# Gated delta-rule attention with a mixture-of-experts gate: the triangular inverse built from a matrix with -1 on its diagonal, and new step orders

**Profiler page.** One profiled execution on the slowest core, in us unless ns is written; L12 is line 12 of the kernel. 1 busy time (PEld: TensorE's weight loads), 2 busy tenths in 40 slices (PEclk: granted clock), 3 DMA queues, 4 the chain that ended last, 5 costly groups with the idle time before them and its releaser, 6 DMA issues.

```text
span 441.5 us, 11960 instructions; the slowest of 8 cores (433.9 to 441.5 us)
## 1 busy us (share of the span) xinstructions
PE 376.4 (85%) x4170; PEld 321.3 (73%) x4170; DVE 354.7 (80%) x932; ACT 332.9 (75%) x855; POOL 310.0 (70%) x340
## 2 busy tenths in 40 slices
PE   0133879799899999999999999999998999987774
PEld 0123667678798989888888888888886878875652
DVE  5618488879899999899989898989798989977433
ACT  1426556757989898988898989898986998976441
POOL 5284489664888888797988898889885856334211
PEclk9997798979999999999999999999998999999875
DMA  8939967856639493949295939484947000000000
GB/s 175 232 123 255 214 177 176 202 146 167 158 98 185 140 226 111 184 121 239 81 206 145 213 99 209 130 188 115 209 137 164 9 19 2 2 1 1 2 0 25
DMA packets 16986, 58.36 MB, mean 132 GB/s; under 512 B 1912, under 2 KB 6560, under 8 KB 12832
## 3 DMA queue, kind: packets, MB, share of 16 engines
q1 hardware_dynamic: 10144, 40.82, 31.2%
q0 software_dynamic: 6784, 16.78, 23.8%
HBM read 74.07 MB, written 0.29 MB: 168 GB/s over the span
## 4 chain that ended last, share of the span: by engine, by line
PE 54%; issue 15%; DVE 12%; DMA 4%; ACT 4%; POOL 2%; SPq 0%; ACTq 0%; DVEq 0%; POOLq 0%
PE b_shared L1480 9%; PE b_shared L1518 7%; PE b_shared L1504 6%; PE b_X L1682 4%; DMA x_other<-in_x 4%; PE b_shared L1492 4%; PE b_shared L1770 3%; DVE conv L1071 2%; PE b_shared L1734 2%; PE b_P L1670 2%; DVE neg_P L1150 2%; PE b_shared L1655 2%; PE b_s L1750 2%; PE b_shared L1646 1%; PE b_s L1716 1%
## 5 line engine op out<-in xcount | busy, mean ns | idle before, releaser
L1071 DVE SCALAR_TENSOR_TENSOR conv<-b_shared,conv_w,conv 128x255 f32<-128x255 f32 (+2 forms) x192 | 82.8, 472 | 19.6 <-ACT conv L829 19.2
L67 POOL TENSOR_TENSOR expert_lo<-weights_raw,expert_hi 128x512 f16<-128x512 f32 x64 | 73.8, 1157 | 6.5 <-DMA expert_hi<-in_wexp 6.2
L880 ACT CAST X_XT<-b_X 128x256 f16<-128x256 f32 x160 | 60.2, 384 | 8.3 <-PE b_X L1682 8.1
L67 POOL TENSOR_TENSOR front_w_lo<-weights_raw,front_w_hi 128x512 f16<-128x512 f32 x48 | 58.4, 1235 | 10.1 <-DMA out_w_hi<-in_wattn 9.8
L1150 DVE TENSOR_TENSOR neg_P<-b_P,level_masks 128x128 f16<-128x128 f32 x160 | 45.2, 282 | 15.9 <-PE b_P L1670 15.3
L1670 PE MATMUL b_P<-X_XT,A_hi 128*128 128x64 f16 x384 | 43.8, 196 | 5.0 <-ACT X_XT L880 2.7
L1682 PE MATMUL b_X<-neg_P,X_XT 128*128 128x64 f16 x320 | 39.3, 195 | 2.0 <-DVE neg_P L1150 1.7
L745 POOL TENSOR_TENSOR E_strict_beta<-E_incl_beta,identity_beta 128x512 f32<-128x512 f32 x16 | 20.3, 1269 | 29.1 <-DVE E_incl_beta L1105 29.1
L1682 PE MATMUL b_X<-X_XT,neg_P 128*128 128x64 f16 x320 | 39.0, 194 | 0.0
L1670 PEld LDWEIGHTS b_P<-X_XT,A_hi 128*128 128x128 f16 x384 | 30.2, 102 | 11.3 <-issue 4.3
L1480 PE MATMUL b_shared<-xT_hi,front_w_hi 128*128 128x256 f16 x128 | 26.8, 294 | 11.1 <-PEq L77 7.9
(11 more groups left out here) (281 smaller groups left out, 1410.0 us busy)
## 6 DMA issues: line engine op xcount, KB each, us to landing
weights_raw<-in_wattn SPq DMA_DIRECT2D x16, 1024.0 KB, 7.3
weights_raw<-in_wexp SPq DMA_DIRECT2D x16, 1024.0 KB, 9.6
expert_hi<-in_wexp POOLq DMA_DIRECT2D x16, 512.0 KB, 10.5
front_w_hi<-in_wattn POOLq DMA_DIRECT2D x16, 384.0 KB, 9.9
decay_rows<-decay_scratch SPq DMA_DIRECT2D x16, 256.0 KB, 7.4
out_w_hi<-in_wattn POOLq DMA_DIRECT2D x8, 256.0 KB, 13.4
x_other<-in_x SPq DMA_DIRECT2D x7, 256.0 KB, 12.3
small_inputs<-in_small SPq DMA_DIRECT2D x1, 265.0 KB, 3.1
```

The lines of the kernel that those rows point to most:

```text
L67: return g.tensor_tensor(S[lo][:, slot, here], S["raw"][:, raw % RAWS, cols], S[hi][:, slot, here], ALU.subtract)
L880: a.copy(grown(XX[x.q], ch, k), grown(b_X, ch, k)).then_inc(s_X[ch], 1)
L1071: ins = v.scalar_tensor_tensor(cv[:, m, old:], src, tap_weight(S, x.j, m, tap), cv[:, m, old:], ALU.mult, ALU.add)
```

**Old kernel.**

- device time, median of 3 runs: 443.89 us (443.08 to 444.22)
- the profiled execution: its own time: 443.65 us
- its span on the slowest core: 441.5 us (the eight cores: 433.9 to 441.5 us)
- PE (TensorE matmul) busy: 376.4 us, 85%
- DVE (VectorE) busy: 354.7 us, 80%
- ACT (ScalarE) busy: 332.9 us, 75%
- POOL (GpSimd) busy: 310.0 us, 70%
- mean granted TensorE clock, slowest core: 0.951
- chain that ended last, by engine: PE 54%, issue 15%, DVE 12%, DMA 4%, ACT 4%, POOL 2%

**Computes.**

```python
xn = layernorm(x)
# attention: 16 q/k heads, 32 v heads of 128, a causal conv with 4 taps, silu, l2norm of q and k
def step(state, inp):
    q_t, k_t, v_t, b_t, d_t = inp
    state = state * d_t[..., None, None]
    Sk = einsum('bhi,bhij->bhj', k_t, state)
    delta = (v_t - Sk) * b_t[..., None]
    state = state + einsum('bhi,bhj->bhij', k_t, delta)
    return state, einsum('bhi,bhij->bhj', q_t, state)
y = o * silu(z); y = y * rsqrt(mean(y * y) + 1e-6) * norm_w; s = y @ W_out.T
# experts: 8, top 2 of softmax(gelu(xn @ rw1) @ rw2), each gelu(xn @ w1 + b1) @ w2 + b2
out = x + s * silu(ffn(xn))
```

**Modification.** The triangular matrix A is now formed with the sign of -beta and with -1 on its diagonal: `matrix_A` and `matrix_M` multiply the similarities by decays that carry -beta, in one operation each; GpSimd's `unit_diagonal` writes -1 on the diagonal of A (before, `decays_strict` took the diagonal out of the decays). With that diagonal the residual needs no product with an identity any more, and the level-0 products, of full width and with the unit diagonal kept in `nP`, write X and its transpose without an identity seed in PSUM. The outputs are negative, so the last sums subtract. The squares of y are one ScalarE operation followed by a VectorE sum (before: four operations with accumulators); the floor of the l2 norm and the epsilon of the rms go to GpSimd. In the prologue the output weights are asked for later and their split is done in the main phase, and the rows of the first other image are asked for there. The stage lists of all engines are set anew; the one of GpSimd is shown, those of ScalarE, VectorE and TensorE are left out. In TensorE's list the stages start from another point of the step (at `out`), and `residual` of chunk 0, `tail_bias`, `state`, `own_router`, `own_logits`, `level_P` 3, 4 and 5 and `correct` of chunk 1 trade places with neighbours; VectorE's list is turned in the same way, so that most of its stages have a lag one higher.

```diff
...
+def other_rows(sp, A, S, i, NT):
+    rows = A["x"].rearrange("(n p) h -> p n h", p=P)[:, NT * (i + 1):NT * (i + 2), :]
+    sp.dma_start(S["xo"][i % PAIR][:], rows).then_inc(S["s_xo"][i % PAIR], 16)
...
             for n, to in (("cw", S["cw"]), ("b1", S["b1"])):
                 sp.dma_start(to[:], A[n]).then_inc(S["s_c2"], 16)
+            other_rows(sp, A, S, 0, NT)
             sp.dma_start(S["raw"][:, 2], A["wattn"][1]).then_inc(S["s_raw"][2], 16)
...
             rstd_of(slice(0, NT), 0)
+            g.dma_start(S["eh"][:, 0], A["wexp"][0]).then_inc(S["s_ehd"][0], 16)
+            g.dma_start(S["fh"][:, 1], A["wattn"][1][:, 0:FW]).then_inc(S["s_fhd"][1], 16)
             g.dma_start(S["oh"][:, 0:2], A["wattn"][0:2, :, FW:HW].rearrange("h p w -> p h w")).then_inc(S["s_ohd"], 16)
-            g.dma_start(S["eh"][:, 0], A["wexp"][0]).then_inc(S["s_ehd"][0], 16)
             g.memset(S["accf"][:], 0.0).then_inc(s_cst, 1)
             g.memset(S["acca"][:], 0.0).then_inc(s_cst, 1)
-            g.memset(S["nP"][:].rearrange("p k u t -> p (k u t)").bitcast(F32), 0.0).then_inc(s_cst, 1)
-            g.dma_start(S["fh"][:, 1], A["wattn"][1][:, 0:FW]).then_inc(S["s_fhd"][1], 16)
+            g.memset(S["nP"][:, 1:].rearrange("p k u t -> p (k u t)").bitcast(F32), 0.0).then_inc(s_cst, 1)
             pool.wait_ge(S["s_raw"][0], 16)
             pool.wait_ge(S["s_fhd"][0], 16)
-            pool.wait_ge(S["s_ohd"], 16)
-            for k in range(HPARTS):
+            for k in range(FRONT):
                 low_half(g, S, "head", 0, k).then_inc(S["s_hlo"], 1)
...
             v.tensor_copy(S["id16"][:].rearrange("p (n t) -> p n t", n=4), ident[:].unsqueeze(1).to_broadcast([P, 4, P]))
+            v.tensor_copy(S["nP"][:, 0], ident[:].unsqueeze(1).to_broadcast([P, 4, P]))
...
-            decay(v.tensor_scalar(S["ngin"][:], S["col"][:, :, 0:32], -1.0, None, ALU.mult))
+            decay(v.tensor_scalar(S["nbeta"][:], S["col"][:, :, 32:64], -1.0, None, ALU.mult))
...
             def other_x(x):
-                if x.j < NO:
-                    spare(sp, s_oT, x.j, PAIR)
-                    sp.dma_start(xo[x.q][:], A["x"].rearrange("(n p) h -> p n h", p=P)[:, NT * (x.j + 1):NT * (x.j + 2), :]) \
-                        .then_inc(s_xo[x.q], 16)
+                i = x.j + 1
+                if i < NO:
+                    spare(sp, s_oT, i, PAIR)
+                    other_rows(sp, A, S, i, NT)
...
             def entering(x):
                 spare(pool, s_E1b, x.j)
-                spare(pool, s_Eb, x.j)
                 for ch in range(2):
-                    b = S["col"][:].rearrange("p n w -> p (n w)")[:, ch * 64 + 32 + 2 * x.j:ch * 64 + 34 + 2 * x.j]
+                    b = S["nbeta"][:].rearrange("p n w -> p (n w)")[:, ch * 32 + 2 * x.j:ch * 32 + 2 * x.j + 2]
                     ins = g.tensor_tensor(four(Ib)[:, :, ch], ident[:].unsqueeze(1).to_broadcast([P, 2, P]),
                                           b.unsqueeze(2).to_broadcast([P, 2, P]), ALU.mult)
                 ins.then_inc(s_Ib, 1)
-            def decays_strict(x):
-                ready(pool, s_E1b, x.j)
-                spare(pool, s_A, x.j)
-                g.tensor_tensor(Eb[:], E1b[:], Ib[:], ALU.subtract).then_inc(s_Eb, 1)
+            def unit_diagonal(x):
+                ready(pool, s_A, x.j)
+                spare(pool, s_Ah, x.j)
+                g.affine_select(out=A1[:], in_=A32[:], pattern=[[0, 4], [1, P]], compare_op=ALU.not_equal, fill=-1.0, base=0,
+                                channel_multiplier=-1).then_inc(s_A1, 1)
             def unit(x):
                 ready(pool, s_ssq, x.j)
                 spare(pool, s_qkn, x.j)
-                g.tensor_tensor(rn[:], ssq[:], S["half"][:], ALU.pow).then_inc(s_rn, 1)
+                g.tensor_scalar(sfl[:], ssq[:], 1e-24, None, ALU.max).then_inc(s_sfl, 1)
+                ready(pool, s_sfl, x.j)
+                g.tensor_tensor(rn[:], sfl[:], S["half"][:], ALU.pow).then_inc(s_rn, 1)
...
-                g.tensor_tensor(Al[x.q][:], A32[:], Ah[x.q][:], ALU.subtract).then_inc(s_Al, 1)
+                g.tensor_tensor(Al[x.q][:], A1[:], Ah[x.q][:], ALU.subtract).then_inc(s_Al, 1)
...
+                g.tensor_scalar(yme[:], ysum[:], 1e-6, None, ALU.add).then_inc(s_yme, 1)
+                ready(pool, s_yme, x.j)
                 g.tensor_tensor(yr[:], yme[:], S["half"][:], ALU.pow).then_inc(s_yr, 1)
...
+            pool.wait_ge(S["s_ohd"], 16)
+            for k in range(FRONT, HPARTS):
+                low_half(g, S, "head", 0, k).then_inc(s_hlo, 1)
             def step(at_lag):
-                at_lag(3, weigh_k)
-                at_lag(3, A_lo)
-                at_lag(2, other_rstd)
-                at_lag(2, unit)
-                at_lag(5, rms)
-                at_lag(2, expert_lo, 1)
-                at_lag(5, y_unit)
-                at_lag(2, expert_lo, 2)
-                at_lag(1, head_lo, 0)
-                at_lag(2, expert_lo, 3)
                 at_lag(1, head_hi)
-                at_lag(1, head_lo, 1)
-                at_lag(1, head_lo, 2)
-                at_lag(2, decays_strict)
-                at_lag(1, entering)
-                at_lag(1, head_lo, 3)
-                at_lag(4, gated_1)
+                at_lag(1, other_rstd)
+                at_lag(1, unit)
+                at_lag(4, rms)
+                at_lag(1, expert_lo, 0)
                 at_lag(0, expert_hi)
-                at_lag(1, expert_lo, 0)
+                at_lag(1, expert_lo, 1)
+                at_lag(2, A_lo)
+                at_lag(4, y_unit)
+                at_lag(1, expert_lo, 2)
+                at_lag(1, expert_lo, 3)
+                at_lag(0, head_lo, 0)
+                at_lag(0, head_lo, 1)
+                at_lag(0, head_lo, 2)
+                at_lag(0, entering)
+                at_lag(1, weigh_k)
+                at_lag(1, unit_diagonal)
+                at_lag(3, gated_1)
+                at_lag(0, head_lo, 3)
...
-                ready(act, s_A, x.j)
+                ready(act, s_A1, x.j)
                 spare(act, s_rs[1], x.j, PAIR)
-                a.copy(Ah[x.q][:], A32[:]).then_inc(s_Ah, 1)
+                a.copy(Ah[x.q][:], A1[:]).then_inc(s_Ah, 1)
...
-                for n in range(4):
-                    ins = a.activation(ysq[:, n, :], y[x.q][:, n // 2, n % 2, :], ACT.Square, accum_out=ysum[:, n:n + 1])
-                ins.then_inc(s_ysq, 1)
+                a.activation(ysq[:], y[x.q][:].rearrange("p c v t -> p (c v) t"), ACT.Square, scale=P ** -0.5).then_inc(s_ysq, 1)
...
-                v.tensor_reduce(ssq[:], sq[:], AX_X, ALU.add).then_inc(s_ssum, 1)
-            def norms_floor(x):
-                ready(dve, s_ssum, x.j)
-                v.tensor_scalar(ssq[:], ssq[:], 1e-24, None, ALU.max).then_inc(s_ssq, 1)
+                v.tensor_reduce(ssq[:], sq[:], AX_X, ALU.add).then_inc(s_ssq, 1)
...
             def decays(x):
                 ready(dve, s_Ib, x.j)
+                spare(dve, s_A, x.j)
                 spare(dve, s_M, x.j)
                 spare(dve, s_kw, x.j)
-                spare(dve, s_Eb, x.j)
                 dve.wait_ge(s_dbc[x.q], 16 * (x.j // PAIR + 1))
                 v.tensor_tensor_scan(E1b[:].rearrange("p u t -> p (u t)"), dbc[x.q][:].rearrange("p v t -> p (v t)"),
                                      Ib[:].rearrange("p u t -> p (u t)"), 0.0, ALU.mult, ALU.add).then_inc(s_E1b, 1)
             def matrix_A(x):
                 ready(dve, s_kk, x.j)
-                ready(dve, s_Eb, x.j)
-                spare(dve, s_Ah, x.j)
-                spare(dve, s_Al, x.j)
+                ready(dve, s_E1b, x.j)
+                spare(dve, s_A1, x.j)
                 if x.j:
                     dve.wait_ge(s_nP[0], (x.j - 1) * NLEV + 1)
                     dve.wait_ge(s_nP[1], (x.j - 1) * NLEV + 1)
-                for w in range(2):
-                    ins = v.tensor_tensor(four(A32)[:, w], sims[:, :, 0, :], four(Eb)[:, w], ALU.mult)
-                ins.then_inc(s_A, 1)
+                both = sims[:, :, 0, :].unsqueeze(1).to_broadcast([P, 2, 2, P])
+                v.tensor_tensor(four(A32), both, four(E1b), ALU.mult).then_inc(s_A, 1)
             def matrix_M(x):
                 ready(dve, s_E1b, x.j)
                 spare(dve, s_o[0], x.j, PAIR)
                 spare(dve, s_o[1], x.j, PAIR)
-                for w in range(2):
-                    ins = v.tensor_tensor(four(M32[x.q])[:, w], sims[:, :, 1, :], four(E1b)[:, w], ALU.mult)
-                ins.then_inc(s_M, 1)
+                both = sims[:, :, 1, :].unsqueeze(1).to_broadcast([P, 2, 2, P])
+                v.tensor_tensor(four(M32[x.q]), both, four(E1b), ALU.mult).then_inc(s_M, 1)
...
-                v.tensor_tensor(new, src, mk.unsqueeze(1).to_broadcast(wide), ALU.mult).then_inc(s_nP[ch], 1)
+                mk = mk.unsqueeze(1).to_broadcast(wide)
+                if k == 0:
+                    v.copy_predicated(new, mk.bitcast(mybir.dt.uint16), src).then_inc(s_nP[ch], 1)
```

(187 more changed lines are left out.)

117 lines of the change are left out of this document (6 added, 111 removed).

**After the run.** The edit cost 8.7% of the run time.

The changed kernel takes 481.88 us (median of 4 runs, 481.09 to 483.53) against 443.57 us: a ratio of 1.087, 95% interval 1.084 to 1.090. It is 38 us slower.

The account below looks back on a forecast made before the run. The prediction took TensorE's own work to bound the middle and GpSimd's wait and splits the start: 443.9 - 7 (TensorE) - 4 (prologue) - 2 (first steps) - 1 (end) = 430 us, range 421 to 440.

Parts of the forecast that it names:

- GpSimd's load: Whole kernel: stays near present; 1.27 us strict-decay subtraction becomes a diagonal fill of like size, two tiny operations are added.
- TensorE sets the pace in the middle: Middle of the run: TensorE busy 24.62 of 25 us, VectorE 22.73; only TensorE's own work counts there.
- The saving of 0.43 us a step on TensorE, from fewer matmul columns: Head steps: dropped seeds and identity products, less wider level-0 products, leave 0.43 us a step, 7 us in 16 steps.
- 4 us from the earlier end of the prologue: Prologue: without the 9.81 us output-weight wait and one split, up to 5 us come off; 4 counted.
- 2 us from the first steps: Conv chain and first steps: other images' rows asked for earlier, VectorE partly waiting for them; 2 us gained.
- 1 us at the end, from the shorter squares: End of the kernel: shorter squares should gain 1 us.
- The strongest way to the other side: Diagonal fill ahead of A's half-precision copy: 1.27 us on the path in all 16 steps, giving 450 us; slower 0.07.

**Why the prediction was wrong.**

The forecast was 430 us (421 to 440), as the sum of a saving on TensorE, an earlier start and a shorter end. The kernel took 481.88 us.

**The main cause.** VectorE's decay scan, which reads two operands from SBUF, is held while GpSimd runs operations from SBUF back to back: in a step of the changed kernel it took 4.49 us and ended 1.09 us after the last of them, where it takes 1.21 us alone. The new order of GpSimd puts three weight splits without a gap where the scan comes. The scan took 3.63 us on average instead of 1.52 us, 33.6 us more in 16 steps. It stands ahead of the masking operations in VectorE's list, so TensorE waited 36.3 us for these, and after an idle stretch of 2.4 us in a step its granted clock was 0.50 for over 3 us. In the first 90 us three more operations of VectorE were held in the same way: a subtraction took 5.47 us and two normalizations 7.40 and 8.49 us. With the stage that waits for the scan moved ahead of the three splits, and nothing else changed, the scans took 1.28 us, the wait for the masks fell to 5.2 us and the kernel took 459.3 us; with waits of GpSimd for the operations of the start as well, and no other change, it took 445.8 us. These gaps took back 36 of the 38 us.

The Trainium skill, page "SBUF — State Buffer", section "Who interferes with whom", states that VectorE and GpSimd share one pair of ports under an exclusive lock, and that a VectorE instruction with two SBUF inputs, or a copy or tensor_scalar in a 2-port mode, contends with a GpSimd instruction that reads SBUF. The traces agree: scan and normalization were held, while the conv operations of VectorE, with one of their two tensors in PSUM, kept their 0.47 us in both kernels. The page gives the hold as one whole instruction of the other engine; here the measurement differs, as it lasted over a run of them (GpSimd's splits take 1.15 us each, and one normalization, 0.41 us alone, took 8.49 us beside seven operations of GpSimd).

**The step that failed.** The prediction compared GpSimd's load, found it nearly unchanged, and put the new order of GpSimd's list at nothing, without a reason. The load was nearly unchanged indeed (303 us busy against 310). What had changed is where its gaps lie. Before, a subtraction that waited for the scan stood behind two splits, and GpSimd stood still for 1.17 us just when the scan ran; this wait looked like waste and was what let the scan run. What was put at nothing came to 33.6 us of longer scans, and with the held operations of the start to 36 us of time.

**That TensorE sets the pace in the middle.** This was true before (24.62 of 25 us busy), and false after the change (22.32 of 25 us), since it now waited for what stood behind VectorE's held scan.

**The saving of 0.43 us a step on TensorE, from fewer matmul columns.** Something of this size is there, but it shows only once the hold is gone and the clock is kept. With the gaps, on a core whose clock was 1.00, three steps in the late middle took 62.2 us (227.93 to 290.18), 20.75 us each; the kernel before needed 21.4 us (240.18 to 304.30 for three). These 0.6 us belong to the new arithmetic and the new orders together. With the new arithmetic and the old orders of all engines a step took 22.5 us and nothing was gained, so how much of it is the columns is open. The core with the steps of 20.75 us ended after 422.4 us, one at clock 0.949 after 424.5 us. So a time below 430 us was within reach of cores that kept their clock, but with waits that the changed kernel does not have; it does not confirm the sum.

**4 us from the earlier end of the prologue.** This was mis-sized: the main phase began 1.7 us earlier. The wait of 9.81 us for the output weights had hidden another one behind it: the expert splits then waited 6.12 us for their raw weights.

**2 us from the first steps.** The sign was wrong: the decay scan of the fourth head began 11.4 us late, with the held operations of VectorE before it.

**1 us at the end, from the shorter squares.** It was not there: from scan 14 to the end the changed kernel took 91.7 us against 90.9, 0.8 us more.

**The strongest way to the other side** was to be the diagonal fill in the chain of matrix A, at 1.27 us a step. The fill took 0.65 us and stands unchanged in the kernels that gave the time back; it isn't the cause. The new arithmetic under the old orders took 440 to 447 us on cores with clocks of 0.943 to 0.958, a few us more than before, so arithmetic alone doesn't explain 38 us either.

**What stays open.** With the gaps 38 of the 40 cores of five executions had a mean granted clock of 0.877 to 0.894, and the one looked at in detail had 0.81 from about 110 to 235 us, where a step took 24.9 us instead of 20.7. That goes with about 20 us (443.2 against 422.4 us on two cores of one execution) and is the likely reason why the repaired kernel is level with the one before and not faster. The slow changed kernel, seen on its slowest core, has no such stretch in the middle (0.95 from 140 to 388 us, with the falls behind the stalls), so it is no part of the 38 us. TensorE was busy 25.00 of 25 us in it, and 24.70 on the core that kept its clock; no run separated what starts it. That a held operation costs its length isn't general either: the kernel before with only a block of GpSimd's list moved back, so that the scan took 2.45 us, ran 457.1 us, and 456.1 us with the gap restored and scans of 1.37 us. There VectorE waited for GpSimd's late result instead (14.7 us against 3.2 us), and the scans' 17 us brought 1 us.

**What to carry to other kernels.**

Before GpSimd's list is reordered, mark the operations of VectorE that read both operands from SBUF, or copy and scale from SBUF to SBUF, and see what GpSimd does at their side in the timeline. An idle wait of GpSimd that ends with such an operation can be useful: keep it, or put the stage that waits for the result ahead of the next long run of splits. What a held operation costs depends on what waits behind it: 36 us here in all, 1 us where VectorE would have waited anyway. An unchanged busy time of an engine says nothing about a reorder; compare the mean duration of each line in both traces first, as a scan that is the same and takes 2.4 times as long pointed at the cause here.

**What the runs showed of the hardware.**

The hold was not bounded by one instruction. A subtraction of 128x64 elements took 5.47 us beside GpSimd's work; the same one took 0.54 us with GpSimd's wait for the scan ahead of the three splits. A normalization of 0.41 us took 8.49 us, beside seven operations of GpSimd from 79.46 to 87.27 us. VectorE first, then GpSimd (its DMA issue, the first of the seven and the last three):

```profile
78.93 8.49 DVE L1261 TENSOR_SCALAR x_other<-x_other,other_mean_var,other_rstd 128x256 f32<-128x256 f32 x1
...
78.80 0.64 POOL L704 DMA_DIRECT2D expert_hi<-in_wexp  x1
79.46 1.16 POOL L68 TENSOR_TENSOR expert_lo<-weights_raw,expert_hi 128x512 f16<-128x512 f32 x1
...
83.91 3.36 POOL L68 TENSOR_TENSOR front_w_lo<-weights_raw,front_w_hi 128x512 f16<-128x512 f32 x3
```

Both long normalizations ended when GpSimd's list came to a semaphore that it had to wait for, the subtraction when it came to a DMA issue. A DMA issue does not always end a hold: the normalization shown began during one, 0.51 us before its end, and was held all the same.

It goes the other way as well. In the kernel before, two splits beside a scan that ran took 3.23 us instead of 2.29 us:

```profile
261.63 1.21 DVE L1105 TENSOR_TENSOR_SCAN E_incl_beta<-decay_rows,identity_beta 128x512 f32<-128x512 f32 x1
...
260.55 3.23 POOL L67 TENSOR_TENSOR front_w_lo<-weights_raw,front_w_hi 128x512 f16<-128x512 f32 x2
```

The two splits took 0.94 us longer (1.18 us the first, 2.11 us the second), and the scan its 1.21 us: it got in between the first and the second. In the changed kernel a scan that started 0.03 us ahead of three splits let all three pass. What decides who is next at such a boundary was not tried, so a plan should not count on it.
